# Attention targets spread through a row in HBM instead of by transposes on TensorE

### What does this kernel compute?

```python
h = relu(layernorm(x)) @ W
src = h @ a1
dst = h @ a2                                  # one "target" number for each node j
e = src[:, :, None] + dst[:, None, :]         # every row i needs the dst of all 500 nodes
e = where(e >= 0, e, 0.2 * e)
attention = softmax(where(adj > 0, e, -9e15), axis=2)
x = x + attention @ h
```

### What was edited?

For the 14 batches of the first seven pairs, TensorE's four transposes per batch and ScalarE's copy out of PSUM go. The SP queue instead stores the 125 x 4 targets of a batch as one row of 500 numbers in HBM, and then loads that row into all 125 partitions of `dst`. The row in HBM keeps the order of partition, then chunk, so `leaky` reads `dst` with a step of 4 elements. The two transfers stand in the SP queue after the loads of x and adjT for the next pair, and ahead of the store, the adj3 loads and the adjN loads of the pair. The last pair keeps the old way.

```diff
+        targets = nc.dram_tensor("targets", (B, N), F32, kind="Internal").ap()
@@ tensor, half
-                    if p >= 1 and k in (2, 3):
-                        spread_targets(now + k - 2, "ATT")
@@ sync
+                def spread_targets(m):
+                    a = m % LANES
+                    sp.wait_ge(target_ready, m + 1)
+                    if m:
+                        sp.wait_ge(targets_stored, 16 * m)
+                    sp.dma_start(targets[m].rearrange("(p c) -> p c", c=C), terms[a][:, 1, :])\
+                        .then_inc(targets_stored, 16)
+                    if m >= LANES:
+                        sp.wait_ge(leaky_ready, leaky_event(m - LANES, C - 1) + 1)
+                        sp.wait_ge(dst_loaded[a], 16 * (m // LANES))
+                    sp.wait_ge(targets_stored, 16 * (m + 1))
+                    sp.dma_start(dst[a][:], targets[m:m + 1].to_broadcast([P, N]))\
+                        .then_inc(dst_loaded[a], 16)
@@ sync, loop over pairs, after load_x and load_adjT
+                    for a in range(LANES):
+                        spread_targets(LANES * (p - 1) + a)
                     if p >= 4:
                         store(LANES * (p - 4))
@@ scalar, leaky
-                        when_emptied(act, ("dst", m))
+                        if m // LANES < LAST:
+                            act.wait_ge(dst_loaded[a], 16 * (m // LANES + 1))
+                        else:
+                            when_emptied(act, ("dst", m))
-                    fn(scores_tile(m, c), dst[a][:], ACT.Prelu, bias=terms[a][:, 0, c:c + 1],
-                       alpha=SLOPE)\
+                    e, from_targets = scores_tile(m, c), dst[a][:]
+                    if m // LANES < LAST:
+                        e = e.rearrange("q (c p) -> q c p", c=C)
+                        from_targets = from_targets.rearrange("q (p c) -> q c p", c=C)
+                    fn(e, from_targets, ACT.Prelu, bias=terms[a][:, 0, c:c + 1], alpha=SLOPE)\
                         .then_inc(leaky_ready, 1)
@@ scalar, half
-                    if p >= 1 and k in (3, 4):
-                        dst_out(now + k - 3)
```

More of the change, by code:

```diff
@@ L200, in build @@
         end_stored = [sem(f"end_stored{i}") for i in range(2)]
+        targets_stored = sem("targets_stored")
+        dst_loaded = [sem(f"dst_loaded{a}") for a in range(LANES)]
         g25_loaded, last_loaded = sem("g25_loaded"), sem("last_loaded")
```

### What does the profiler show before the change?

The page is one execution under the profiler, slowest core; times in us unless marked ns, Lnnn a source line. Parts: engine busy times, 40 slices in busy tenths (PEclk is TensorE's granted clock), DMA queues, the critical chain, the costliest instruction groups (busy, mean ns, idle before and its releaser), DMA issues.

```text
span 1414.9 us, 22908 instructions
## 1 busy us (share of the span) xinstructions
PE 1384.6 (98%) x8508; PEld 1030.5 (73%) x8508; DVE 936.2 (66%) x2762; ACT 830.8 (59%) x1478; POOL 167.7 (12%) x212
## 2 busy tenths in 40 slices
PE   6999999999999999999999999999999999998998
PEld 4666767777777767777777777777777777776797
DVE  3666776667665876567766677665766567566774
ACT  3444457654676458664575646765467644677673
POOL 1011000010001110111111101111011110011122
PEclk9999999999999999999999999999999999999999
DMA  6300100020001210022000220002100111001031
GB/s 174 121 18 1 63 11 1 11 89 31 2 1 65 83 39 1 0 78 87 9 30 3 85 78 14 24 21 85 61 9 30 39 60 53 8 30 46 35 105 47
DMA packets 45128, 61.83 MB, mean 44 GB/s; under 512 B 2289, under 2 KB 44378, under 8 KB 45018
## 3 DMA queue, kind: packets, MB, share of 16 engines
q1 hardware_dynamic: 43715, 59.78, 12.2%
q10 hardware_dynamic: 1303, 0.58, 0.1%
HBM read 56.06 MB, written 4.10 MB: 43 GB/s over the span
## 4 chain that ended last, share of the span: by engine, by line
PE 93%; DVE 2%; ACT 2%; SPq 1%; DMA 1%; issue 1%
PE Y L455 27%; PE L L445 25%; PE M L472 8%; PE Z L434 7%; PE M L426 7%; PE L L513 4%; PE M L464 3%; PE L L633 3%; PE L L505 2%; PE L L521 1%; DMA bf_rows<-in_bf_rows 1%; PE L L487 1%; PE L L629 1%; PE L L601 1%; SPq L910 1%
## 5 line engine op out<-in xcount | busy, mean ns | idle before, releaser
L445 PE MATMUL L<-qT,xT 128*125 128x500 f32 x896 | 431.4, 583 | 0.0
L455 PEld LDWEIGHTS Y<-zaug,S 125*125 125x125 f32 x3584 | 408.5, 187 | 11.2 <-issue 11.1
L455 PE MATMUL Y<-zaug,S 125*125 125x129 f32 x3584 | 416.5, 273 | 0.0
L1556 DVE TENSOR_TENSOR S<-S,adjT 125x500 f32<-125x500 f32 x448 | 301.2, 690 | 121.1 <-ACT S L1140 111.4
L1140 ACT ACTIVATE S<-L 125x500 f32<-125x500 f32 x448 | 253.5, 587 | 45.9 <-PE L L445 45.8
L1563 DVE SCALAR_TENSOR_TENSOR ysum<-zaug,Y 125x258 f32<-125x258 f32 x224 | 95.0, 424 | 202.7 <-PE Y L455 202.2
L445 PEld LDWEIGHTS L<-qT,xT 128*125 128x125 f32 x896 | 150.2, 188 | 103.0 <-issue 85.7
L1147 ACT ACTIVATE tT<-M,b 128x500 f32<-128x500 f32 x112 | 75.8, 677 | 145.4 <-PE M L464 145.2
L1136 ACT ACTIVATE zaug<-Z 125x512 f32<-125x512 f32 x112 | 66.9, 597 | 152.8 <-PE Z L434 152.4
L987 POOL TENSOR_TENSOR rstd<-var_eps,neg_half 125x4 f32<-125x4 f32 (+1 forms) x66 | 71.8, 1088 | 669.9 <-DVE var_eps L1455 578.9
L434 PEld LDWEIGHTS Z<-w0T,xT 128*125 128x125 f32 x896 | 113.6, 189 | 36.1 <-issue 36.1
(11 more groups left out here) (250 smaller groups left out, 1391.7 us busy)
## 6 DMA issues: line engine op xcount, KB each, us to landing
adjT<-in_adjT SPq DMA_DIRECT2D x18, 976.6 KB
adjN<-in_adj SPq DMA_DIRECT2D x16, 976.6 KB
adj<-in_adjT SPq DMA_DIRECT2D x14, 976.6 KB
X<-in_x SPq DMA_DIRECT2D x15, 250.0 KB
out_x<-X SPq DMA_DIRECT2D x14, 250.0 KB
w1g<-in_w1g SPq DMA_DIRECT2D x1, 640.0 KB
w2g<-in_w2g SPq DMA_DIRECT2D x1, 640.0 KB
wqT<-in_wqT SPq DMA_DIRECT2D x1, 384.0 KB
```

The costliest lines, as they stand in the source:

```text
L445: mm(LOGIT[c], x_of(n)[:, chunk(c)], qT[:], start=True, stop=True)\
L455: ins = mm(y_out(ic), S[:, jc, chunk(ic)], zaug[a][:, jc, :], start=(jc == 0), stop=(jc == C - 1))
L1556: tt(S[:, c, :], S[:, c, :], adjT[m % LANES][m // LANES % 2][0:P, c, :], ALU.mult).then_inc(S_ready, 1)
```

### How fast was the old version?

| what | value |
|---|---|
| median of 3 runs | 1416.6 us (1416.39 to 1416.92) |
| profiled execution, its own time | 1416.8 us |
| its span in the trace | 1414.9 us |
| TensorE (PE) busy | 1384.6 us, 98% of the span |
| VectorE (DVE) busy | 936.2 us, 66% |
| ScalarE (ACT) busy | 830.8 us, 59% |
| chain that ended last | PE 93%, DVE 2%, ACT 2%, SP queue 1%, DMA 1%, issue 1% |
| DMA | 61.83 MB, mean 44 GB/s |

### What was expected?

TensorE, busy for 98% of the span, bounds the kernel; steps 2 and 3 return 3 x 0.4 + 4 x 0.56 = 3.4 us over the pairs. Predicted 1413.0 us, 8 in 10 between 1410.2 and 1415.4.

### Did it help?

The edit hardly moved the run time (+0.14%).

| what | before | after |
|---|---|---|
| median of 20 runs | 1416.87 us | 1418.8 us |
| ratio after / before, 95% interval | | 1.0014 [1.0007, 1.002] |
| span of the profiled execution | 1414.9 us | 1416.4 us |
| TensorE busy | 1384.6 us | 1384.1 us |
| ScalarE busy | 830.8 us | 849.3 us |

The account below looks back on a forecast made before the run.

Parts of the forecast that it names:

- The gain of the transposes: Ends of steps 2 and 3: 0.44 us of TensorE per batch, at most 6.2 us, of which 3.4 us returns.
- ScalarE's lost copy lies off the path: ScalarE's copy out of PSUM, which the change removes: not on the path, so no term in the sum.
- The transfers are hidden: Targets ready at the start of steps 2 and 3, wanted by leaky in step 4, some ten us between: no cost.
- The Prelu keeps its 0.703 us: ScalarE's Prelu in leaky: the sum adds nothing for reading with a step of four elements.
- the strongest way to be slower: Prelu reading with a step of four may take longer; about 1427 us then; slower by over 0.2% given 0.08.
- Its price: Longer Prelu: half a microsecond more in the 28 ahead of tT's copy, all on the path, less the 3.4 gained.

### Why the forecast of a gain was wrong

The main cause: the changed kernel's Prelu reads the spread targets with a step of four elements, and takes 1.208 us instead of 0.703. With the same transfers but the row stored in the order of the nodes, so that the Prelu reads one element after another, the kernel took 1413.99 us instead of 1418.8, against 1416.87 before the change. With the step alone put into the kernel before, it took 1424.23 us. (Below, a step's length is the distance from its first q product on TensorE to the next step's; "the step of four" is that of the read.)

**The gain of the transposes: right.** The prediction read 0.44 us of TensorE per batch from the distance between starts, not from the 0.60 us of the group's row, and took off what TensorE would then wait for VectorE's x_add and masks: 0.1 and 0.3 us returned in steps 2 and 3 of pairs 1 to 3, 0.22 and 0.34 us from pair 4 on, 3.4 us in all. Measured were 0.15 and 0.34 us (0.80 in one pair), then 0.18 to 0.20 and 0.33 to 0.34 us, 4.0 us in all; 0.47 us of that belongs to ScalarE's copy, as the next paragraph shows, which leaves 3.5. Step 4 of pairs 4 to 7, which the prediction did not look at, lost 0.07 us in each, because its q product takes that much longer where no transposes stand ahead of it. (The forecast's own sum, 1416.6 less 3.4, is 1413.2 us and not the 1413.0 that it states.)

**ScalarE's lost copy lies off the path: wrong in two places.** In step 3 of pair 3 the copy stood with a layer norm ahead of tT (the result that ScalarE writes out of PSUM for TensorE's second linear product), and TensorE waited for tT. Its second linear product there, first before, then after the change:

```profile
520.21 1.10 PE L472 MATMUL M<-tT,w1T 128*128 128x500 f32 x2 [1.15 <-ACT tT L1147]
```

```profile
521.69 1.11 PE L476 MATMUL M<-tT,w1T 128*128 128x500 f32 x2 [0.68 <-ACT tT L1166]
```

That is 0.47 us more than forecast. In step 4 of pairs 1 to 3 TensorE waited for tT behind the copy too (0.22 us in pair 1). Without the copy, and with the Prelu short, that wait is gone, and the step is 0.15 us shorter in each. No run took away the copy alone; both readings rest on the order of the instructions in the trace.

**The transfers are hidden: right.** With the Prelu short and both transfers in place nothing was lost in steps 5 to 10. In the changed kernel no wait of ScalarE ends with a transfer into `dst`: each load is issued at least 16.8 us ahead of the first Prelu that reads it. The queue waits 230.0 us for the targets (L895), as its own rows show (us in total, times, longest):

```profile
SPq L874 <- DVE rowmax L1616: 495.8, 14, 85.1
SPq L895 <- DVE terms L1521: 230.0, 14, 26.4
...
SPq L917 <- DVE X L1717: 94.6, 8, 19.9
```

Most of that came out of other waits: before the change the queue waited 548.5 us for the adjN tiles to come free (now 495.8, L874) and 232.3 us ahead of the stores (now 94.6, L917).

**The Prelu keeps its 0.703 us: the step that failed.** The prediction named the longer Prelu as the strongest way to be slower, guessed half a microsecond (0.505 was measured), gave "slower by over 0.2%" a chance of 0.08, and left the term out of the sum. No row of the kernel before showed ScalarE reading with a step of four float32, so the duration of a read with step one was carried to an access nothing had measured. The Trainium skill has a page on this, "SBUF — State Buffer", section "Door 1: The DMA port swizzle": SBUF has lines of 16 bytes, consecutive accesses within a line run at full rate and two are needed per line. The traces agree in the main: a step of two (two elements per 16 bytes) took 0.752 us, 0.05 more than a step of one, and a step of four (one element per 16 bytes) 1.208. The same paragraph says that four float32 can be strided for free; here the measurement decides, and they cannot. A step of three and other element sizes were not run, so where between 8 and 16 bytes the price sets in stays open.

**Its price was also wrong, both ways.** The prediction put 14 us on the path: half a microsecond for each of the 28 Prelus that stand ahead of tT's copy, none for the other 28. Measured, the longer Prelus cost 5.6 us in all: steps 4 to 11 of the changed kernel less those of the kernel with the row stored by nodes, without the 1.35 us that a stretch of lower clock on TensorE cost the latter in step 11. That is a fifth of the 28.3 us (56 times 0.505) that ScalarE worked longer. The ones ahead of tT cost 2.1 us, some 0.3 us in each of seven steps of pairs 1 to 3. From pair 4 on they cost nothing, since tT then waits for TensorE's transposes anyway: in step 6 of pair 4, tT starts 7.59 us into the step before and 7.60 us after the change. The ones at the end of a step, which the prediction left out, cost 3.5 us: ScalarE has almost no gap from there through the exponentials of the next step, and TensorE waits for the second of them. With the long Prelu kept for the second batch alone, the odd steps lost 3.4 us and the even steps 6, 8 and 10 nothing; the time was 1416.46 us.

So 4.2 us of gain met 5.6 us of loss: 1.4 us slower by the step lengths, 1.5 us by the spans, 1.9 us by the medians.

### What carries over to other kernels?

When a change lets data arrive in another order, price the instruction that reads it in that order, not the one in the trace; if no row shows such an access, it is a term of the sum with a range, not a remote chance. On an engine that is 60% busy, look for the stretch in which it has no gap: there an instruction that got longer reaches the bounding engine, here one step later. Where a reordering has to be paid, put it on the side with slack: the store of 500 single numbers made no step from 5 to 10 longer, the strided read cost 5.6 us. With the reordering moved to the store, the change as a whole is 2.9 us faster than the kernel before, 1413.99 against 1416.88 us.

### What did the runs show of the hardware?

ScalarE's Prelu over 125 x 500 float32 took 0.702 us reading with a step of one element, 0.752 us with two and 1.208 us with four. A step of two cost 0.05 us, and most of the price comes between two and four.

In pair 7, after the same 1.94 us without work for TensorE, its granted clock stayed at 1.00 (2.4 GHz) in the profile of the kernel before (near 1296 us), and fell to 0.51 (1.2 GHz) for about 3 us in that of the kernel with the row stored by nodes (near 1292 us), whose step was 1.35 us longer. It also fell with the step of four alone (1.28 us), and in none of the other three profiles, which have the same gap. What decides which of the two happens was not tried, so it is not shown whether it has to do with the change. Either way an execution may carry a microsecond of clock, which matters when a change is worth four.
